# Row tiles for the scores of layers 1 and 3, key/value parts at the head of layer 1's attentions, and a channel-major readout and group norm in layer 0

## The diff under test

In layer 0 the products with r are all made on VectorE, in four pieces, and each scan follows its own product with k. The readout moves the scanned state (256 columns) against a 32-column weight into four column tiles of two banks, so that its result has channels on partitions; the group norm's sums are matmuls too, the gate and Wo are in the new channel order, and the transposes of z are gone. The fill parts are spread anew. In layers 1 and 3 the scores contract over a 32-row tile that holds one pair of heads, or one head; the queries are written with full-height instructions, and their zero fills are gone. In layer 1 one context call handles all four heads of a step, and four of each attention's eight key/value parts come at its head, where ScalarE takes them out ahead of its first exponentials; the others follow steps 2, 4 and 7 and the last context. The host packs four more constant matrices (`to_head`, `same_head`, `own_quarter`, `wv_turned`).

```diff
-FILL = {'maa': (0, 1), 'vb': (1, 3), 'att': (3, 6), 'zT': (6, 7), 'wo': (7, 9), 'f': (9, 11), 'kk': (11, 12), 'fv': (12, 14),
+FILL = {'maa': (0, 1), 'vb': (1, 5), 'att': (5, 6), 'mu': (6, 7), 'var': (7, 9), 'rs': (9, 10), 'wo': (10, 11), 'f': (11, 12), 'kk': (12, 13),
+        'fv': (13, 14),
         'b': (14, 15), 'kv': (15, 16)}
 SLICES = KV_SLICES // 2
...
-    p += turn("s", "v", "r") + turn("v", *[f"vb{n}" for n in range(S0)]) + turn("s", "vtok") + turn("v", "g")
-    p += fill('vb') + turn("s", "bonus") + turn("v", "att") + fill('att') + turn("s", "zT") + fill('zT')
+    p += turn("s", "v", "r") + turn("v", *[f"vb{n}" for n in range(S0)]) + turn("s", "vp") + turn("gate", "g")
+    p += turn("s", "bonus") + fill('vb') + turn("v", "att0", "att1") + fill('att') + turn("v", "mu") + fill('mu') + turn("v", "var")
+    p += fill('var') + turn("v", "rs") + fill('rs')
...
-        head_sum = consts[:, P:P + HC]
+        to_head = consts[:, P:P + EC * P].rearrange("p (e q) -> p e q", e=EC)
+        same_head = consts[:, P + EC * P:2 * P + EC * P]
+        own_quarter = consts[:, 2 * P + EC * P:NCONST]
...
-        qz = cut(z_a, 0, NH, T)
+        qz = cut(z_a, 0, EC, 2, T)
...
-            pe_tokens(pe, "vtok", lambda k: mixed(2)[:, k, :], lambda k: w0[:, W0.index('Wv'), k, :], EC)
-            mix_ready(4)
-            pe_tokens(pe, "g", lambda k: mixed(4)[:, k, :], lambda k: w0[:, W0.index('Wg'), k, :], EC)
-            pe_fill(pe, 'vb')
+            pe.wait_ge(S("turned_in"), 16)
+            pe_channels(pe, turns.open(pe, "vp"), lambda k, e: wv_turned[:, k, e * P:(e + 1) * P], lambda k: mixed(2)[:, k, :])
+            project("g", 4, W0.index('Wg'))
 
             pe.wait_ge(S("ruk"), EC)
             bank = turns.open(pe, "bonus")
-            for c in range(TC):
-                for e in range(EC):
-                    at = c * H0 + e * HC
-                    m = pe.matmul(bank[:, at:at + HC], ruk[:, e, c * P:(c + 1) * P], head_sum, start=True, stop=True)
+            for e in range(EC):
+                m = pe.matmul(bank[:, 0:T], to_head[:, e, :], ruk[:, e, :], start=(e == 0), stop=(e == EC - 1))
             turns.close(m)
-
-            bank = turns.open(pe, "att")
+            pe_fill(pe, 'vb')
+
+            banks = [turns.open(pe, f"att{m}") for m in range(2)]
             for e in range(EC):
-                pe.wait_ge(S("read_v"), e + 1)
-                pe.wait_ge(S("read_g"), e + 1)
-                for c in range(TC):
-                    for n in range(S0):
-                        at = ((c * EC + e) * S0 + n) * HC
-                        m = pe.matmul(bank[:, at:at + HC], st[:, e, n, c * P:(c + 1) * P], head_sum, start=True, stop=True)
+                for half in range(2):
+                    pe.wait_ge(S("read"), 2 * e + half + 1)
+                    for j in range(S0 // 2):
+                        m = pe.matmul(banks[half][H0 * j:H0 * (j + 1), 0:T], to_head[:, e, 0:H0], st[:, e, S0 // 2 * half + j, 0:T],
+                                      start=(e == 0), stop=(e == EC - 1))
+                    if e == EC - 1:
+                        turns.close(m)
+            pe_fill(pe, 'att')
+
+            pe.wait_ge(*turns.emptied("att1"))
+            bank = turns.open(pe, "mu")
+            for k in range(2):
+                m = pe.matmul(bank[:, 0:T], same_head, att[:, k, :], start=(k == 0), stop=(k == 1))
             turns.close(m)
-            pe_fill(pe, 'att')
-            bank = turns.open(pe, "zT")
+            pe_fill(pe, 'mu')
+
+            pe.wait_ge(S("gn_square"), 1)
+            bank = turns.open(pe, "var")
+            for k in range(2):
+                for j in range(P // H0):
+                    m = pe.matmul(bank[H0 * j:H0 * (j + 1), 0:QUART], same_head[:, 0:H0], squared[:, k, QUART * j:QUART * (j + 1)],
+                                  start=(k == 0), stop=(k == 1))
+            turns.close(m)
+            pe_fill(pe, 'var')
+
+            pe.wait_ge(S("gn_inv"), 1)
+            bank = turns.open(pe, "rs")
+            turns.close(pe.matmul(bank[:, 0:T], same_head, inv_spread.rearrange("p a b -> p (a b)"), start=True, stop=True))
+            pe_fill(pe, 'rs')
+            pe.wait_ge(S("w0b_in"), 16)
             pe.wait_ge(S("z"), 1)
-            for e in range(EC):
-                for c in range(TC):
-                    m = pe.transpose(bank[:, e * T + c * P:e * T + (c + 1) * P], z[:, c, e * P:(e + 1) * P], ident[:, :])
-            turns.close(m)
-            pe_fill(pe, 'zT')
-            pe.wait_ge(S("w0b_in"), 16)
-            pe.wait_ge(*turns.emptied("zT"))
-            pe_block_out(pe, "wo", lambda k: zT[:, k, :], lambda k: w0[:, W0.index('Wo'), k, :], EC)
+            pe_block_out(pe, "wo", lambda k: z[:, k, :], lambda k: w0[:, W0.index('Wo'), k, :], EC)
...
-            bank = turns.wait_full(s, "vtok")
-            turns.done(s.activation(vtok, two(bank), ACT.Copy), "vtok")
+            bank = turns.wait_full(s, "vp")
+            turns.done(s.activation(vp, two(bank), ACT.Copy), "vp")
             bank = turns.wait_full(s, "g")
-            s.activation(gtok, two(bank), ACT.Tanh, scale=0.5).then_inc(S("gate_tanh"), 1)
+            s.activation(gate_b, two(bank), ACT.Tanh, scale=0.5).then_inc(S("gate_tanh"), 1)
+            bank = turns.wait_full(s, "bonus")
+            turns.done(s.activation(bonus, bank[:, 0:T], ACT.Copy), "bonus")
             act_fill(s, 'vb')
-            bank = turns.wait_full(s, "bonus")
-            turns.done(s.activation(bonus, bank[:, 0:TC * H0].rearrange("p (c h) -> p c h", c=TC), ACT.Copy), "bonus")
 
             s.activation(warm[:, :], ident[:, 0:1], ACT.Sqrt)
-            s.wait_ge(S("gn"), 5)
-            s.activation(gsum, gvar, ACT.Sqrt).then_inc(S("gn_root"), 1)
             act_fill(s, 'att')
-            bank = turns.wait_full(s, "zT")
-            turns.done(s.activation(zT, two(bank), ACT.Copy, scale=0.5), "zT")
-            act_fill(s, 'zT')
+            s.wait_ge(*turns.emptied("mu"))
+            s.activation(squared, att, ACT.Square).then_inc(S("gn_square"), 1)
+            act_fill(s, 'mu')
+            s.wait_ge(*turns.emptied("var"))
+            s.activation(ginv, gvar, ACT.Sqrt).then_inc(S("gn_root"), 1)
+            act_fill(s, 'var')
+            act_fill(s, 'rs')
             act_fill(s, 'wo')
...
+            def read(e):
+
+                v.wait_ge(S("scan"), S0 * (e + 1))
+                for half in range(2):
+                    part = st[:, e, S0 // 2 * half:S0 // 2 * (half + 1), 0:T]
+                    v.tensor_tensor(part, part, wide(rkvw["r"][:, e, :], 1, [P, S0 // 2, T]), ALU.mult).then_inc(S("read"), 1)
+
             v.wait_ge(S("w_done"), 1)
+            v.wait_ge(S("s0_set"), 1)
             for n in range(S0):
                 e, d0 = divmod(2 * n, S0)
                 bank = turns.wait_full(v, f"vb{n}")
                 turns.done(v.tensor_tensor(st[:, e, d0:d0 + 2, 1:T + 1], two(bank), wide(rkvw["k"][:, e, :], 1, [P, 2, T]), ALU.mult),
                            f"vb{n}")
-            v.wait_ge(S("s0_set"), 1)
-            v.wait_ge(*turns.emptied(f"vb{S0 - 1}"))
-            for e in range(EC):
-                for n in range(S0):
-                    chain = st[:, e, n, 1:T]
-                    v.tensor_tensor_scan(chain, rkvw["w"][:, e, 0:T - 1], chain, col('a_s0', e * S0 + n), ALU.mult, ALU.add)\
+                v.wait_ge(*turns.emptied(f"vb{n}"))
+                for d in (d0, d0 + 1):
+                    chain = st[:, e, d, 1:T]
+                    v.tensor_tensor_scan(chain, rkvw["w"][:, e, 0:T - 1], chain, col('a_s0', e * S0 + d), ALU.mult, ALU.add)\
                      .then_inc(S("scan"), 1)
-                if e == 0:
+                if n == S0 // 2 - 1:
+                    read(0)
+                if n == S0 - 2:
 
                     bank = turns.wait_full(v, "g")
                     v.wait_ge(S("gate_tanh"), 1)
-                    turns.done(v.scalar_tensor_tensor(out=gtok, in0=gtok, scalar=1.0, in1=two(bank), op0=ALU.add, op1=ALU.mult), "g")
-                v.wait_ge(S("scan"), S0 * e + READ_V)
-                part = st[:, e, 0:READ_V, 0:T]
-                v.tensor_tensor(part, part, wide(rkvw["r"][:, e, :], 1, [P, READ_V, T]), ALU.mult).then_inc(S("read_v"), 1)
+                    turns.done(v.scalar_tensor_tensor(out=gate_b, in0=gate_b, scalar=1.0, in1=two(bank), op0=ALU.add, op1=ALU.mult), "g")
+            read(1)
             v.wait_ge(S("own_term"), 1)
-            bank = turns.wait_full(v, "att")
-            turns.done(v.tensor_tensor(
-                att2.rearrange("p c (e h d) -> p c e h d", e=EC, d=S0),
-                bank.rearrange("p (c e d h) -> p c e h d", c=TC, e=EC, d=S0),
-                att.rearrange("p c (e h d) -> p c e h d", e=EC, d=S0), ALU.add), "att")
-
...
+            for m in range(2):
+                bank = turns.wait_full(v, f"att{m}")
```

(220 more changed lines are left out.)

40 lines of the change are left out of this document (8 added, 32 removed).

## The computation

```python
# layer 0: a recurrent layer, 32 heads of 8 channels
step:  out = einsum('bhk,bhkd->bhd', r_t, u*a + s);  s = a + w_t*s      # a = k_t v_t^T
att = group_norm(out, per head of 8) * gn_w + gn_b
x = x + att * silu(x5[4] @ Wg.T) @ Wo.T
x = x + sigmoid(xr @ ffn_Wr.T) * (square(relu(xk @ ffn_Wk.T)) @ ffn_Wv.T)
# layer 1: self-attention, cross-attention, MLP; 16 heads of 16 channels
scores = q @ k.T / sqrt(16);  scores = scores*mask - 10000*(1 - mask)
ctx = softmax(scores) @ v
# layer 2: two cross-attentions with 16 heads of 128 channels, then an MLP
kh = ctx_2048 @ wk;  vh = ctx_2048 @ wv          # does not depend on x
# layer 3: 16 heads of 16 channels, 128 queries and 512 keys per core, then an MLP
```

## Where the time went without the edit

| what | value |
|---|---|
| median of 3 runs | 478.58 us |
| range of the 3 runs | 476.42 to 514.4 us |
| the profiled execution | 474.11 us |
| its span, slowest core (the cores: 467.8 to 472.2 us) | 472.2 us |
| granted TensorE clock, mean | 0.978 to 0.982 on all cores |

### One profiled run, no edit

One profiled execution on the slowest core, in us unless ns is written; L12 is line 12 of the kernel. 1 busy time (PEld: TensorE's weight loads), 2 busy tenths in 40 slices (PEclk: granted clock), 3 DMA queues, 4 the chain that ended last, 5 costly groups with the idle time before them and its releaser, 6 DMA issues.

```text
span 472.2 us, 6790 instructions; the slowest of 8 cores (467.8 to 472.2 us)
## 1 busy us (share of the span) xinstructions
PE 429.0 (91%) x2516; PEld 347.0 (73%) x2516; DVE 226.0 (48%) x430; ACT 202.0 (43%) x472; POOL 167.0 (35%) x219
## 2 busy tenths in 40 slices
PE   3898689978999889998999999899999998989986
PEld 2587678866777667776777889767888877755665
DVE  3349354338463595635034655533565550174340
ACT  1123024355665167571334656423665524145513
POOL 2503501509430266302063757434567633100000
PEclk9899589999999999999999999999999999999999
DMA  7951048240121020005559000043000000000000
GB/s 186 335 176 44 1 121 279 90 151 7 44 68 46 0 90 1 1 2 180 221 182 348 4 0 3 1 133 158 2 1 2 1 0 1 0 0 1 1 1 12
DMA packets 6932, 34.21 MB, mean 72 GB/s; under 512 B 786, under 2 KB 2036, under 8 KB 4852
## 3 DMA queue, kind: packets, MB, share of 16 engines
q1 hardware_dynamic: 6900, 33.78, 21.5%
HBM read 33.64 MB, written 0.13 MB: 72 GB/s over the span
## 4 chain that ended last, share of the span: by engine, by line
PE 73%; DVE 17%; ACT 3%; issue 3%; POOL 2%; DMA 2%; SPq 0%; POOLq 0%; ACTq 0%; DVEq 0%
PE ps L1243 6%; PE ps L385 6%; PE ps L394 6%; PE ps L1221 5%; PE ps L1252 5%; PE ps L531 5%; PE ps L540 4%; PE ps L1203 4%; PE ps L930 4%; PE ps L907 3%; PE ps L917 3%; PE ps L1232 3%; DVE z_a L767 2%; PE ps L362 2%; PE ps L1531 2%
## 5 line engine op out<-in xcount | busy, mean ns | idle before, releaser
L1100 POOL TENSOR_TENSOR z_a<-z_a 128x512 f32<-128x512 f32 x32 | 40.0, 1270 | 42.8 <-DVE z_a L1058 42.8
L1450 POOL TENSOR_TENSOR z_a<-z_a,z_w 128x512 f32<-128x512 f32 x32 | 33.2, 1039 | 44.1 <-DVE z_w L1382 44.1
L907 PE MATMUL ps<-z_a 128*128 128x256 f32 x128 | 33.2, 390 | 6.4 <-DVE z_a L1058 6.4
L1317 ACT ACTIVATE z_a<-ps,z_w 128x257 f32<-128x257 f32 x64 | 29.9, 473 | 20.3 <-DVE z_w L1374 20.3
L345 POOL TENSOR_SCALAR rstd<-mv 128x1 f32<-128x1 f32 x16 | 4.3, 270 | 90.8 <-DVE mv L335 85.5
L1243 PE MATMUL ps<-z_a,kv_zone 128*128 128x256 f32 x128 | 34.6, 392 | 1.8 <-DVE w_lo L1392 1.6
L1008 ACT ACTIVATE z_a<-z_a 128x256 f32<-128x256 f32 x64 | 27.2, 496 | 16.6 <-DVE z_a L1064 16.6
L1221 PE MATMUL ps<-kv_zone,z_w 128*128 128x257 f32 x128 | 33.2, 382 | 0.2
L540 PE MATMUL ps<-z_s,ctxT 128*128 128x256 f32 x128 | 32.5, 399 | 0.0
L1390 DVE TENSOR_SCALAR w_hi<-ps,cols 128x256 fp32r<-128x256 f32 x32 | 15.5, 484 | 35.1 <-PE ps L1252 34.6
L907 PEld LDWEIGHTS ps<-z_a 128*128 128x128 f32 x128 | 22.8, 189 | 12.7 <-DVE z_a L1058 7.7
(11 more groups left out here) (234 smaller groups left out, 955.2 us busy)
## 6 DMA issues: line engine op xcount, KB each, us to landing
z_s<-wkv_dram SPq DMA_DIRECT2D x16, 512.0 KB, 5.2
z_a<-w_dram SPq DMA_DIRECT2D x2, 1024.0 KB, 13.7
z_w<-w_dram SPq DMA_DIRECT2D x2, 1024.0 KB, 6.6
z_s<-wq_dram SPq DMA_DIRECT2D x1, 2048.0 KB, 9.3
z_a<-wo_dram SPq DMA_DIRECT2D x1, 2048.0 KB, 12.4
z_a<-wq_dram SPq DMA_DIRECT2D x1, 2048.0 KB, 10.0
z_w<-wo_dram SPq DMA_DIRECT2D x1, 2048.0 KB, 15.9
z_a<-fc_dram SPq DMA_DIRECT2D x2, 1024.0 KB, 18.9
```

Source lines behind the costliest of these rows:

```text
L907: m = pe.matmul(ps[:, p, (j % HALF) * T:(j % HALF + 1) * T], qz[:, HPG * g + j, q * P:(q + 1) * P], kb[:, head_rows(HPG * g + j)[0], :], s ...
L1100: g.tensor_tensor(part, part, wide(mask_add[:, i % 2, :], 1, [P, HALF, T]), ALU.add).then_inc(S("at_add"), 1)
L1317: m = s.activation(pr[h % 2][:, q, :], ps[:, 2 * (h % 2) + q, 0:KEYS], ACT.Exp, bias=small["neg"][h % 2][:, q:q + 1], accum_out=small["sum ...
L1450: g.tensor_tensor(part, part, wide(small["inv"][h % 2], 2, [P, TC, T]), ALU.mult).then_inc(S("l2_norm"), 1)
```

## Measured

Change in run time: -5.0%.

| | before | after |
|---|---|---|
| median of 4 runs | 478.69 us | 454.68 us |
| range | 476.42 to 514.4 us | 452.15 to 455.26 us |
| the profiled execution | 474.11 us | 454.35 us |
| its span, slowest core | 472.2 us | 452.6 us |
| its cores | 467.8 to 472.2 us | 445.0 to 452.6 us |

The ratio is 0.9503, with a 95% interval of 0.9448 to 0.9559: about 24 us less. Executions in which the cores of one die ran several per cent longer at a lower clock are left out of every ratio and comparison here, which is why a ratio can differ from that of two medians. Against those the gain is about 20 us, and the traces of the slowest cores give the same (472.2 to 452.6 us).

The account below looks back on a forecast made before the run. The prediction took TensorE to pace the kernel where the change acts, until VectorE or ScalarE takes over. Its terms: 478.6 - 6 (layer 0) - 14 (layer 1) - 6 (layer 3) = 452.6, stated as 453 us, range 444 to 464.

Parts of the forecast that it names:

- TensorE paces the kernel, so that less TensorE time shortens the end: Whole kernel: TensorE, busy 91% of the span, sets the pace where the change acts, until VectorE or ScalarE takes over.
- Layer 0: minus 6 us: Layer 0: readout's last matmuls fall from 6.99 to about 1 us; moved reads are made up for, group norm comes out even.
- Layer 1, row tiles overlap: Layer 1's scores: matmuls on different row tiles overlap, so scores fall from about 2.1 to 1.1 us per step.
- Layer 1, ScalarE takes over at 3.5 us a step, minus 14 us: Layer 1's attentions: ScalarE becomes the pace, steps fall from some 4.7 us, it starts perhaps 1.5 us later; 7 us per attention.
- Layer 1, the parts at the head: Layer 1's attentions: three key/value parts leave the loop for its idle head; no separate size given.
- Layer 3: minus 6 us: Layer 3: halved scores save 5 us, fewer query pieces 2 to 3 us of the head; ScalarE limits it to 6 us.
- The way to end slower: the clock falls in the attentions: Both attentions: waiting TensorE's clock halves, some 25 us of matmuls per attention cost 50, time about 490 us; chance of slower 0.02.

## Review

### Why the prediction was nearly right in its sum, and wrong in layer 3

The forecast was 453 us from 478.6, range 444 to 464; the measured time is 454.7 us. The main cause of the outcome is that layer 1's two attentions, which TensorE paced, were given less TensorE work: it was busy there for 84.8 us instead of 103.9 (98 to 194 us after, 105 to 217 us before), and the attentions fell by 16.9 us, 50.8 to 41.2 and 61.0 to 53.7 us. They kept that gain only because four key/value parts (pieces of layer 2's keys and values, 8 matmuls each) now fill the head of each attention, where TensorE would else have lost its clock. Layer 0 gave 6 to 7 us, and layer 3 took 2.9 us back.

- **TensorE paces the kernel, so that less TensorE time shortens the end.** Right in layer 0 and the attentions, where 19.1 us less of TensorE brought 16.9 us; wrong in layer 3. With all score matmuls of a step on one row tile, which adds 13.8 us of TensorE time to the attentions, they took 8.3 us more.
- **Layer 0: minus 6 us.** The sum was right, 6.2 us at the mask of layer 1, but by terms that cancel. The readout ends 7.8 us earlier: its last matmuls take 0.64 us, where 1 was forecast, instead of 6.99. From there to the output product it takes 12.4 us, against 10.7 before, where the prediction had the group norm come out even; the first key/value part behind the readout took 3.30 us at the lower clock. Fewer parts behind the output product gave back 1.2 us. On the way to the mask 1.1 us went again, as one part took 3.14 instead of 1.73 us with the clock at 0.50 from 84 to 86 us. With all of layer 0 put back the mask lands at 105.2 instead of 98.7 us and the kernel takes 461.2 us.
- **Layer 1, row tiles overlap.** Right, and read from ten 32-row matmuls of another stage that were busy for 2.0 us. Scores of a step take 1.06 us; with all of them on one row tile they take 1.92 us, and the attentions 8.3 us more.
- **Layer 1, ScalarE takes over at 3.5 us a step, minus 14 us.** The size was near (16.9), the mechanism was not this. Of the first attention's 41.2 us TensorE is still 21.0 us of the chain, VectorE 11.4 and ScalarE only 5.3. ScalarE is full only in one stretch of the loop (9.75 of 10 us at 110 to 120 us); from 118.8 to 129.4 us the chain runs through VectorE and GpSimd. ScalarE's first exponentials came 8.4 us behind the mask instead of 6.3, 2.1 us later, where 1.5 was priced. The forecast's own terms (a step of 4.7 us down to 3.5, eight steps, less 1.5 us) make 8.1 us per attention and not the 7 that it wrote.
- **Layer 1, the parts at the head.** The prediction priced them as TensorE time that leaves the loop. With the parts back in the loop the attentions took 14 to 16 us more, nearly all of their gain, and the kernel 471.9 us, beside 474.4 us of the kernel before on that chip. At the head the parts keep TensorE busy; without them the mean clock there was 0.56 and the first steps ran at half speed. By an estimate from the slowest core's chain that is some 12.5 of its 15.4 us, and only about 3 us are the loop time that was priced. The losses of single parts put back (8.3 us for the row tiles, 14 to 16 for the key/value parts, 5.7 for the joined context) add up to more than 16.9 us, so they are not shares of it.
- **Layer 3: minus 6 us.** This is the step that failed. Its slowest cores went from 60.6 to 63.5 us. Shorter scores left TensorE idle for 2.6 instead of 0.9 us ahead of the first transposes, the clock fell to half on seven of eight cores, and the transposes, scores and context after it took about 1.9, 2.0 and 1.85 us instead of 1.02, 1.06 and 1.00. With six filler matmuls in that gap layer 3 takes 56.0 us on all cores, and the kernel 448.1 us instead of 454.7. With layer 3 as it was before and the rest changed, the kernel takes 452.4 us. The term itself was too large as well: a half's scores went from 1.72 to 1.06 us, 0.66 us less where 0.8 was forecast, and with the clock up the work saved is worth 4.6 us and not 6. Whether the longer wait or the shorter scores ahead of it brought the clock down was not separated.
- **The way to end slower: the clock falls in the attentions.** The mechanism is real and the place was wrong: it struck layer 3, where no filler stood, and struck the attentions in the run without the parts at their head. The prediction treated it as all or nothing, with 2% of chance, rather than asking for every stage how long TensorE would wait. Its 490 us do not follow from its terms either: 25 us more in each of two attentions on top of 453 us is 503. Four of eight cores also ran the output product behind the second attention in 5.3 to 5.4 instead of 3.7 us, with a granted clock near 0.5; nothing was run on that.

So the sum came out better than its terms, and part of that is luck. By the traces the slowest core gained 19.7 us where 26 was forecast: 3 us too little in layer 1, 9 too much in layer 3. By the timed runs it gained 24 us, but the kernel before was 3 to 4 us slower in these than in its other executions (474.1 us in the profiled one).

The Trainium skill, "TensorE: Matmul & The Clock Gate", section "HAM oscillation — how this bites in real kernels", says that a stretch of work that waits long enough for its next input finds the array at half speed when it goes on. By that rule a kernel that shortens one burst has to look at the wait behind it; the trace agrees on seven cores (idle 2.61 us, then 1.97 instead of 1.09 us for the transposes), while the eighth kept its clock through the same 2.61 us.

### What to carry to other kernels

When TensorE work is made shorter in front of a wait, ask stage by stage how long the engine will then stand idle, and put independent work, or filler matmuls, into just that gap: here 2.8 us of filler took layer 3 from 63.5 to 56.0 us on the slowest cores. Heads of 16 or 32 channels need no full-height, zero-padded operand: put them on different 32-row tiles, since matmuls on one tile do not overlap (the changed kernel alternates the tiles in issue order; no other order was run). Issue the matmuls of all four column tiles together: half of them alone took as long as all (0.56 against 0.57 us), and splitting them around transposes cost 0.7 us per step.

### What the runs showed of the hardware

- The loss in layer 3 comes in steps and not as a spread: 56.0 us with the clock up, 60.4 to 60.5 us or 63.2 to 63.5 us with it down for a while, on all cores of the changed kernel and of the four runs that kept its layer 3 without filler. The same program with the same 2.6 us of idle lost its clock on seven cores and kept it on the eighth.
- Four float32 matmuls of 512 columns take 1.14 us on four row tiles, where they took 3.70 us one after the other at full height; four of 256 columns take 1.06 us over two row tiles against 1.92 us on one.
- Eight context matmuls on four column tiles take 0.57 us, and four on two column tiles 0.56 us.
- Where the clock stays up, a stage takes the same time on all cores of a run: the second attention of the changed kernel 53.66 to 53.69 us. So a stage mark tells differences that total times, with intervals of 2 to 3 us, do not. Where the clock falls this no longer holds (48.1 to 49.6 us for the first attention with the parts back in the loop).
